# First attention: a head's two partial sums joined on GpSimd and VectorE, denominators counted once a group

### What does this kernel compute?

```python
attn = jnp.einsum('gqd,gkd->gqk', q, k) * norm
attn = jax.nn.softmax(attn, axis=-1)
ctx = jnp.einsum('gqk,gkd->gqd', attn, v)
```

### What does the change do?

GpSimd adds the two sums of heads 0 to 2 into `sums[:, 1, a, :]` after its eight additions of a group, and VectorE those of head 3 (`join`), between its second and third maximum of a later group. `count` runs once a group, after the second weighing of the next group, and the copy of `den` comes after ten exponentials in place of four.

```diff
                     for p in range(2):
                         for a in range(4):
                             pool.wait_ge(p_ready, 16 * g + 8 * p + a + 5)
-                            if g > 0:
-                                pool.wait_ge(den_part, 2 * g + p - 1)
+                            if g > 0 and p == 0:
+
+                                pool.wait_ge(joined_pool if a < 3 else joined_dve, 3 * g if a < 3 else g)
+                            elif g > 0 and a == 0:
+                                pool.wait_ge(den_part, g)
                             pool.tensor_tensor(sums[:, p, a, :], prob[:, 2 * p, a, :], prob[:, 2 * p + 1, a, :],
                                                ALU.add).then_inc(summed, 1)
+                    for a in range(3):
+                        pool.wait_ge(summed, 8 * g + 5 + a)
+                        pool.tensor_tensor(sums[:, 1, a, :], sums[:, 0, a, :], sums[:, 1, a, :],
+                                           ALU.add).then_inc(joined_pool, 1)
...
-                def count(g, p):
-                    pe.wait_ge(summed, 8 * g + 4 * p + 4)
-                    if p == 0 and g > 0:
+                def count(g):
+                    pe.wait_ge(joined_pool, 3 * g + 3)
+                    pe.wait_ge(joined_dve, g + 1)
+                    if g > 0:
                         pe.wait_ge(den_taken, g)
                     for a in range(4):
-                        mm = pe.matmul(den[HN * a:HN * (a + 1), :], ones[:, :], sums[:, p, a, :],
-                                       start=(p == 0), stop=(p == 1))
+                        mm = pe.matmul(den[HN * a:HN * (a + 1), :], ones[:, :], sums[:, 1, a, :], start=True, stop=True)
                     mm.then_inc(den_part, 1)
...
                     score_t(g, 1)
-                    if g > 0:
-                        count(g - 1, 1)
                     score_t(g, 2)
...
                     weigh(g, 1)
+                    if g > 0:
+                        count(g - 1)
                     ahead(10)
...
                     score_t(g, 15)
-                    count(g, 0)
                     weigh(g, 3)
-                count(GROUPS - 1, 1)
+                count(GROUPS - 1)
...
-                    for s in range(4):
+                    for s in range(10):
                         weights(g, s)
                     if g > 0:
                         take_den(g - 1)
-                    for s in range(4, 15):
+                    for s in range(10, 15):
                         weights(g, s)
...
+                def join(g):
+                    dve.wait_ge(summed, 8 * g + 8)
+                    dve.tensor_tensor(sums[:, 1, 3, :], sums[:, 0, 3, :], sums[:, 1, 3, :], ALU.add).then_inc(joined_dve, 1)
+
                 def maxima(g):
                     for s in range(8):
+                        if s == 2 and g > 1:
+                            join(g - 2)
...
                     if g + 1 < GROUPS:
                         maxima(g + 1)
+                    else:
+                        join(g - 1)
                     if g > 0:
                         normalize(g - 1)
+                join(GROUPS - 1)
                 normalize(GROUPS - 1)
```

More of the change, by code:

```diff
@@ L555, in attention0 @@
     weighed, summed, den_part = k.sem("a0_weighed"), k.sem("a0_summed"), k.sem("a0_den_part")
+    joined_pool, joined_dve = k.sem("a0_joined_pool"), k.sem("a0_joined_dve")
     ctx_taken, den_taken, recip_done, ctx_done = (
@@ L760, in take_den @@
                 def take_den(g):
-                    act.wait_ge(den_part, 2 * g + 2)
+                    act.wait_ge(den_part, g + 1)
                     act.copy(den_raw[:, g % 2, :], den[:, :]).then_inc(den_taken, 1)
```

### What did one profiled run look like?

How to read it: one execution, slowest core, us unless ns; L and a number is a source line. 1 busy time by engine, 2 the same in 40 slices (tenths; PEclk the granted TensorE clock), 3 DMA queues, 4 the chain that set the end, 5 groups by cost and what they waited for, 6 DMA issues and landing times. The chain is left out here.

```text
span 2530.0 us, 30699 instructions
## 1 busy us (share of the span) xinstructions
PE 2272.0 (90%) x10175; PEld 1640.1 (65%) x10176; DVE 1182.8 (47%) x1942; ACT 742.0 (29%) x1287; POOL 676.7 (27%) x572
## 2 busy tenths in 40 slices
PE   6997999898999999999999999999968875999970
PEld 4664444356877788888788898878745543566640
DVE  3343888566565443435544333444755852111114
ACT  4223666423322222222322222222223221121211
POOL 1002666543124411112222111212630412000016
PEclk8998999998999999999999999999988886999995
DMA  6546766232235533333344333334634315212225
GB/s 258 200 157 169 216 189 160 87 109 73 116 142 180 186 144 151 109 155 143 144 160 142 152 120 124 133 141 160 230 88 148 108 46 220 94 66 66 65 76 179
DMA packets 115839, 354.60 MB, mean 140 GB/s; under 512 B 9680, under 2 KB 10064, under 8 KB 99280
## 3 DMA queue, kind: packets, MB, share of 16 engines
q1 hardware_dynamic: 92320, 284.64, 32.9%
q0 software_dynamic: 16080, 54.28, 5.9%
q10 hardware_dynamic: 7360, 14.68, 1.5%
HBM read 236.43 MB, written 117.00 MB: 140 GB/s over the span
## 5 line engine op out<-in xcount | busy, mean ns | idle before, releaser
L1324 POOL TENSOR_TENSOR e_w_lo<-e_w_raw,e_w_hi 128x512 fp32r<-128x512 f32 x192 | 262.8, 1369 | 945.9 <-ACT e_w_hi L1541 944.4
L1385 PE MATMUL e_h<-e_x_hi,e_w_hi 128*128 128x512 f32 (+1 forms) x1024 | 366.3, 358 | 28.6 <-DVE e_w_lo L1652 16.5
L1387 PE MATMUL e_h<-e_x_hi,e_w_lo 128*128 128x512 f32 (+1 forms) x1024 | 363.4, 355 | 0.0
L1386 PE MATMUL e_h<-e_x_lo,e_w_hi 128*128 128x512 f32 (+1 forms) x1024 | 363.4, 355 | 0.0
L1662 DVE CAST e_g_hi<-e_g_raw 128x640 fp32r<-128x640 f32 (+1 forms) x192 | 98.6, 513 | 551.7 <-ACT e_g_raw L1533 551.2
L1424 PE MATMUL e_y<-e_w_hi,e_g_hi 128*128 128x512 f32 x832 | 330.3, 397 | 2.7 <-POOL e_w_lo L1324 2.5
L1425 PE MATMUL e_y<-e_w_lo,e_g_hi 128*128 128x512 f32 x832 | 324.8, 390 | 0.0
L1426 PE MATMUL e_y<-e_w_hi,e_g_lo 128*128 128x512 f32 x832 | 324.3, 390 | 0.0
L1533 ACT ACTIVATE e_g_raw<-e_h,e_b_sb 128x512 f32<-128x512 f32 (+1 forms) x256 | 155.9, 609 | 461.4 <-PE e_h L1387 450.2
L1385 PEld LDWEIGHTS e_h<-e_x_hi,e_w_hi 128*128 128x128 f32 x1024 | 196.3, 192 | 61.1 <-issue 14.6
L1541 ACT ACTIVATE e_w_hi<-e_w_raw 128x512 fp32r<-128x512 f32 x192 | 121.3, 632 | 371.9 <-PE e_y L1426 365.1
(11 more groups left out here) (308 smaller groups left out, 3096.9 us busy)
## 6 DMA issues: line engine op xcount, KB each, us to landing
e_w_raw<-in_w SPq DMA_DIRECT2D x96, 1024.0 KB, 6.9
dispatch<-e_bproj SPq DMA_DIRECT2D x8, 4096.0 KB, 18.0
qk_parts<-a_parts SPq DMA_DIRECT2D x16, 1024.0 KB, 4.3
ctx_t<-in_wmod SPq DMA_DIRECT2D x12, 1024.0 KB, 8.2
e_wgu<-in_wgu SPq DMA_DIRECT2D x8, 1408.0 KB, 17.2
a_stacks<-qk_parts SPq DMA_DIRECT2D x20, 512.0 KB, 7.6
dispatch<-zero_rows POOLq DMA_DIRECT2D x10, 1024.0 KB, 11.3
ctx_t<-dispatch SPq DMA_DIRECT2D x8, 1280.0 KB, 7.9
```

The lines of the kernel that those rows point to most:

```text
L1324: pool.tensor_tensor(w2l[:, c % 2, :], w2_raw[:, c // GROUP % 2, c % GROUP, :], w2h[:, c % 2, :].bitcast(F32), ALU.subtract).then_inc(w2_s ...
L1385: pe.matmul(out, wh[:, c, :], xh[:, c, rows], start=(c == 0), stop=False)
L1386: pe.matmul(out, wh[:, c, :], xl[:, c, rows], start=False, stop=False)
L1387: mm = pe.matmul(out, wl[:, c, :], xh[:, c, rows], start=False, stop=(c == KC - 1))
```

### How long did it take before?

| | |
|---|---|
| time, median of 3 | 2517.76 us (2516.69 to 2523.09) |
| profiled execution: time, span | 2531.68 us, 2530.0 us |
| PE busy | 2272.0 us, 90% |
| DVE, ACT, POOL busy | 1182.8, 742.0, 676.7 us |
| counts of the first attention, first and last start | 242.8 and 483.7 us |
| 258 to 273 us, busy of 15.00: PE, DVE, ACT, POOL | 15.00, 12.94, 9.40, 9.12 us |
| granted TensorE clock, 242 to 485 us | 1.00 |

### Faster or slower?

Slower: a run takes 0.71% more time than it did.

The changed kernel takes 2541.34 us, the median of six runs (2537.38 to 2542.96), beside 2520.43 us for the kernel before (2505.35 to 2524.92). The ratio is 1.0071, with a 95% interval of 1.0052 to 1.0089: about 18 us slower, where the two medians alone differ by 20.9 us. The spans of the two profiled executions differ by only 10.3 us, since that of before, at 2531.68 us, lay above the median of its runs; so the stage is compared piece by piece.

What follows compares the result with a forecast made beforehand. Within a group it took TensorE to be held in turn by ScalarE's exponentials and VectorE's maxima. 2517.8 + 12 for the groups + 3.8 at the end gave about 2533 us; it predicted 2532 us, range 2514 to 2541.

Steps and rivals of the forecast that it cites:

- the early count: Early in a group: without it the first score products come perhaps 0.6 us sooner; after VectorE's join, about 0.2 us saved.
- the copy of the denominators: ScalarE's copy of the denominators, moved among a group's late exponentials: may add 0.1 us.
- the count ahead of the fourth weighing: Before a group's last weighing: it filled a gap until the last exponential ends, so removing it saves about 0.
- VectorE's join: Before VectorE's third maximum: at 1.24 us it moves that maximum's end from 361.25 to 362.5, giving back most of the saving.
- the count behind the second weighing: Between a group's second weighing and sixth pair of scores: what follows comes at once, so its 1.0 us is paid in full.
- The group's sum: Each group costs about 0.8 to 0.9 us more, which over 14 groups makes 12 us.
- three joins at the end: On GpSimd between the last sum and the last count: 3 x 1.28 = 3.8 us, nothing overlapping.
- The strongest other case: TensorE's own work sets the pace: 1.0 us saved in each of 15 groups, less 3.8, about 2507 us; chance of faster 0.13.

### Why the prediction came out right, and where its terms missed

Here a count is the products with the matrix of ones, a weighing the products of the exponentials with v, a pair of scores the two products of which VectorE takes the maxima in one instruction, and a group is taken from one copy of the contexts to the next.

**The main cause: the places. The one count that was left went into a slot where it costs 0.86 us a group, and the early count taken away gave back only 0.45 us; the copy of the denominators went among the late exponentials, where it costs 0.49 us.** With these places alone changed, both counts kept and nothing joined, a group went from 15.89 to 16.78 us and the kernel became 0.54% slower. With the joins alone a group stayed at 15.89 us and the time at 0.9991 of before. The whole change gave 16.80 us a group, 1.0071 of before.

- **That the count ahead of the fourth weighing saved nothing: right.** It had filled the wait for the last exponential. After the change TensorE waits 0.97 us there, and with a count put back into that slot, its result unused, a group took 16.80 us, the same as without.
- **That the early count saves 0.2 us: undersized.** The fifth pair of scores came 0.45 us earlier. The step that failed is that VectorE's join, priced at 1.24 us, would give most of the saving back. The join took 0.74 us within a group, the fifth pair did not wait for VectorE, and without any join, with the places alone changed, it came at the same time (6.12 us behind the copy of the contexts, 6.13 us with joins).
- **That the count behind the second weighing is paid in full: right, at 0.86 us for the forecast 1.0 us.** The sixth pair went from 0.45 us early to 0.41 us late, and VectorE's wait for it rose from 0.78 to 1.63 us.
- **That the copy of the denominators among the late exponentials adds 0.1 us: the term most out in a group.** ScalarE runs its exponentials there without a pause, and the third weighing waits for them. With the copy removed and VectorE reading PSUM instead, a group took 16.31 us, so the copy costs 0.49 us: more than half of what a group lost.
- **The group's sum, 0.8 to 0.9 us, met the 0.91 us measured by luck, because its terms missed in opposite ways:** -0.45 + 0.86 + 0.49 = 0.90, where the forecast had -0.2 + 1.0 + 0.1.
- **That three joins at the end cost 3.8 us: right in kind, a little undersized.** They took 4.15 us between GpSimd's last sum and the last count. From that sum to the next stage was 6.95 us before and 11.95 us after; the other 0.88 us is the last count, which took 1.94 us in place of 1.06 us at the lower clock. With the last group alone counted as before, without its joins, it was 6.98 us. That the stretch from the last copy of the contexts to the next stage grew by 3.76 us, almost the forecast figure, is luck: the copy itself had come late.
- **The last group was left out of the sum.** It grew by 5.1 us in the profiled execution, and the clock fell to 1.2 GHz in it: a weighing took 1.93 us in place of 1.06 us. With a count put back into every group the clock held there, and that group took 14.87 us in place of 19.67 us. How often it falls in the timed runs no run here shows: each kernel was traced once, and the mean clock of a whole run (0.934 to 0.941 for the changed kernel) does not tell where it fell.

The forecast's terms add up to 15.8 us of loss, 2533.6 us, and it named 2532 us with a range up to 2541 us. Measured were 21.7 us in this stage of the profiled executions and about 18 us by the ratio, which makes 2535.6 us of the 2517.76 us it started from; the median of 2541.34 us itself lies just above the range. The last group's 5.1 us are the one large piece of the stage that the sum lacks; that they make the difference in the timed runs is not shown. The strongest other case, one count fewer saving 1.0 us in each group, fell with the put-back count: TensorE's own work did not set the pace, although the trace had shown it busy 223.00 of 223.00 us over the groups.

### What carries over to other kernels?

Price work on a busy engine by its slot, not by its length: find what the instruction behind it waits for, and if that ends no earlier, removing the work saves nothing, and moving it to a place where others wait at once costs its length. A row that shows an engine always busy can hold such waits when its ends are modelled; putting the work back with its result unused is a cheap test. Where a small copy moves to an engine's unbroken run, charge it at nearly full length (here 0.49 of 0.58 us) until the trace shows a pause there.

### What did the runs show of the hardware?

The product of two operands in SBUF on VectorE took 0.69 us with GpSimd idle (at 505.92 us in the changed kernel), and the join beside GpSimd's joins 1.73 us; GpSimd's joins lay between 1.26 and 1.74 us. In the changed kernel VectorE's join began at 362.39 us and took 0.74 us; GpSimd's third join, begun behind it at 362.54 us, took 1.72 us. Each engine was slowed beside the other in one of these places. The Trainium skill, "SBUF — State Buffer", section "Who interferes with whom", says that a VectorE instruction with two SBUF inputs contends with a GpSimd instruction that reads SBUF; these numbers agree.

The clock fell in the last group of the changed kernel, of the one whose last group alone was as before, and, for a shorter time, of the one with the places alone changed (0.68 from 490 to 495 us) and of the one with its count ahead of the fourth weighing (0.68 from 485 to 490 us); it held at 1.00 through the last weighing with the copy removed and with the count put back. In the changed kernel TensorE had been busy 1.40 of 2.00 us just before. The Trainium skill, "TensorE: Matmul & The Clock Gate", section "What's actually happening", says that the clock follows how busy the engine has lately been, with 1.2 and 2.4 GHz as its two levels; the fall to 0.50 agrees. The kernel with the copy removed, busy 3.15 of 5.00 us from 470 to 475 us, kept 1.00, so why the clock fell in some of these kernels and not in others no run here shows.
